# Registers filled once a chunk, and a second queue for the count matrix, in a graph kernel's three block sums

### What does this kernel compute?

```python
def gcn_layer(h, W, b):
    h = h @ W
    msg = norm[:, None] * h[row]
    agg = jax.ops.segment_sum(msg, col, num_segments=N)
    return agg + b
h = jax.nn.relu(gcn_layer(x, W1, b1))
h = jax.nn.relu(gcn_layer(h, W2, b2))
return gcn_layer(h, W3, b3)
```

### What does the change do?

The requests for quarters 1 and 3 of each chunk move from SyncE to ScalarE, which has no other work in this block. On VectorE one load fills 25 registers at the head of each chunk, ahead of the chunk's waits; before, each add read its own column just before its wait.

```diff
--- before.py
+++ after.py
@@ -1936,7 +1936,7 @@
         ring = c.sb("ring", [P, QUARTERS, QW], I16)
         bank = c.banks()
         loaded = [c.sem(f"loaded{i}") for i in range(QUARTERS)]
-        asked, turn, used, added = (c.sem(x) for x in ("asked", "turn", "used", "added"))
+        asked, asked_a, turn, used, added = (c.sem(x) for x in ("asked", "asked_a", "turn", "used", "added"))
 
         def over_pairs(eng, step):
             for i in range(2):
@@ -1948,14 +1948,25 @@
         with nc.Block() as block:
             @block.sync
             def _(sp):
-                def step(s, i):
+                def step(s, i, eng=sp):
                     chunk = s * 2 + i
-                    for q in range(QUARTERS):
-                        at_least(sp, used, (chunk - 1) * QUARTERS + q + 1)
-                        sp.sem_inc(asked, 1)
-                        sp.dma_start(ring[:, q, :], d["counts"][:, q, bass.ds(chunk * (CG // SUB), CG // SUB), :].rearrange("p u n -> p (u n)")
+                    for q in (0, 2):
+                        at_least(eng, used, (chunk - 1) * QUARTERS + q + 1)
+                        eng.sem_inc(asked, 1)
+                        eng.dma_start(ring[:, q, :], d["counts"][:, q, bass.ds(chunk * (CG // SUB), CG // SUB), :].rearrange("p u n -> p (u n)")
                                      ).then_inc(loaded[q], 16)
                 over_pairs(sp, step)
+
+            @block.scalar
+            def _(act):
+                def step(s, i, eng=act):
+                    chunk = s * 2 + i
+                    for q in (1, 3):
+                        at_least(eng, used, (chunk - 1) * QUARTERS + q + 1)
+                        eng.sem_inc(asked_a, 1)
+                        eng.dma_start(ring[:, q, :], d["counts"][:, q, bass.ds(chunk * (CG // SUB), CG // SUB), :].rearrange("p u n -> p (u n)")
+                                     ).then_inc(loaded[q], 16)
+                over_pairs(act, step)
 
             @block.tensor
             def _(pe):
@@ -1983,14 +1994,16 @@
             def _(v):
                 def step(s, i):
                     chunk = s * 2 + i
+                    v.load(firsts, k["block_i"][0:1, bass.ds(chunk * CG, CG)])
                     for b in range(CG):
                         g = chunk * CG + b
-                        base = v.value_load(k["block_i"][0:1, bass.ds(g, 1)], min_val=0, max_val=N - WA)
+                        base = v.snap(firsts[b], min_val=0, max_val=N - WA)
                         if b == 0:
                             v.wait_ge(used, (chunk + 1) * QUARTERS)
                         at_least(v, added, g)
                         nodes = agg[0:rows, bass.ds(base, WA)]
                         nc.vector.tensor_tensor(nodes, nodes, bank[i][0:rows, b * WA:(b + 1) * WA], ALU.add).then_inc(added, 1)
+                firsts = [v.alloc_register(f"dense{layer}_first{b}") for b in range(CG)]
                 over_pairs(v, step)
```

### Where does the old version spend its time?

How to read it: one execution, slowest core, us unless ns; L and a number is a source line. 1 busy time by engine, 2 the same in 40 slices (tenths; PEclk the granted TensorE clock), 3 DMA queues, 4 the chain that set the end, 5 groups by cost and what they waited for, 6 DMA issues and landing times. The chain is left out here.

```text
span 13047.7 us, 240819 instructions
## 1 busy us (share of the span) xinstructions
PE 9354.9 (72%) x53568; PEld 5308.0 (41%) x53568; DVE 8694.8 (67%) x20030; ACT 3754.5 (29%) x10332; POOL 6265.3 (48%) x6290
## 2 busy tenths in 40 slices
PE   0776676776677755588889999998834547998655
PEld 0444444444444444344444444444433224444423
DVE  5388888888888889899987676667686113111211
ACT  0355555555555530133332333233200000000000
POOL 0077777777777740377777777777700000000000
PEclk9988888888888876788875555555556778998776
DMA  3733333333333333222221111111134653553464
GB/s 127 192 95 97 96 97 93 97 97 96 97 97 97 93 108 111 67 75 75 77 62 44 43 44 44 43 44 43 40 131 182 265 235 131 194 196 118 184 271 180
DMA packets 1116005, 1460.04 MB, mean 112 GB/s; under 512 B 476529, under 2 KB 949850, under 8 KB 1061388
## 3 DMA queue, kind: packets, MB, share of 16 engines
q1 hardware_dynamic: 912710, 1365.28, 31.6%
q0 software_dynamic: 202624, 88.67, 3.1%
HBM read 1078.67 MB, written 374.33 MB: 111 GB/s over the span
## 5 line engine op out<-in xcount | busy, mean ns | idle before, releaser
L923 POOL DMA_INDIRECT table<-send_msg,send_idx x3125 | 3092.5, 990 | 1046.7 <-issue 900.5
L1288 POOL DMA_INDIRECT table<-send_msg,send_idx x3125 | 3065.0, 981 | 1051.7 <-issue 791.9
L961 PE MATMUL send_joined<-send_hot_k,send_hot_p 125*125 125x500 bf16 x5000 | 1423.0, 436 | 1185.7 <-ACT send_stage L1033 708.7
L1333 PE MATMUL send_joined<-fc_w,send_hT 49*128 49x320 f32 x6250 | 1977.9, 682 | 94.6 <-DVE send_prod L1489 93.3
L1993 DVE TENSOR_TENSOR aggT<-aggT,dense_bank 128x20 f32 x2400 | 422.7, 176 | 2202.1 <-DVE aggT L1993 1508.3
L1500 DVE TENSOR_REDUCE send_msg<-send_prod 128x32 f32<-128x640 f32 x1250 | 1225.6, 981 | 783.9 <-DMA table<-send_msg,send_idx 783.9
L1977 PE MATMUL dense_bank<-dense_ring,terms 125*64 125x500 fp8e4 x9600 | 1199.7, 409 | 648.0 <-DVE aggT L1993 618.7
L961 PEld LDWEIGHTS send_joined<-send_hot_k,send_hot_p 125*125 125x125 bf16 x5000 | 746.0, 158 | 1912.0 <-issue 1682.0
L1489 DVE TENSOR_TENSOR send_prod<-send_joined,send_xrow 128x640 f32<-128x640 f32 (+2 forms) x1430 | 1261.0, 882 | 125.9 <-issue 79.9
L1103 DVE TENSOR_SCALAR send_hot_k<-iota_k,send_keys 125x1000 bf16<-125x1000 f16 x2500 | 1271.1, 551 | 0.0
L1333 PEld LDWEIGHTS send_joined<-fc_w,send_hT 49*128 49x128 f32 x6250 | 1006.4, 285 | 631.0 <-issue 432.2
(11 more groups left out here) (301 smaller groups left out, 11656.0 us busy)
## 6 DMA issues: line engine op xcount, KB each, us to landing
dense_ring<-counts SPq DMA_DIRECT2D x384, 1562.5 KB
counts<-send_stage SPq DMA_DIRECT2D x160, 1250.0 KB, 5.9
bucket_planes<-table SPq DMA_DIRECT2D x200, 560.0 KB
table<-send_msg,send_idx POOLq DMA_INDIRECT x6250
send_prods<-products SPq DMA_DIRECT2D x3125, 30.6 KB
send_ea<-in_ea_t SPq DMA_DIRECT2D x1250, 72.0 KB
send_ea<-in_ea_t SPq DMA_DIRECT2D x1250, 48.0 KB
products<-products_stage SPq DMA_DIRECT2D x50, 937.5 KB
```

Source lines behind the costliest of these rows:

```text
L923: pool.indirect_dma_start(rows, bass.IndirectOffsetOnAxis(ap=idx[:, slot, t:t + 1], axis=0), msg[:, slot, t, at:msgw], None).then_inc(land ...
L961: mm = nc.tensor.matmul(block_ps[:, half, :], hot_p[:, half_slot, t, 0:QA], hot_k[:, half_slot, t, half * HALF:(half + 1) * HALF], start=( ...
L1288: pool.indirect_dma_start(rows, bass.IndirectOffsetOnAxis(ap=idx[:, slot, t:t + 1], axis=0), msg[:, slot, t, :], None).then_inc(landed[slo ...
L1333: nc.tensor.matmul(joined[:, t % 4 if narrow(s, odd) else t, 0:nin * nout], hT[own, slot, t // 2 * P:(t // 2 + 1) * P], w2[own, :], start= ...
```

### What were the times without the change?

| what | us |
|---|---|
| median of the runs | 13050.34 (13050.32 to 13052.34) |
| the profiled execution, its time | 13049.63 |
| its span | 13047.7 |
| layer 0: first matmul, last add | 9998.4, 10764.6 |
| layer 1: first matmul, last matmul | 10912.5, 11965.1 |
| layer 1: last add seen | 11988.95 |
| layer 2: first matmul, last add | 12215.5, 12973.2 |

### What did the forecast say?

VectorE's adds were taken to bound layers 0 and 2, TensorE layer 1. Savings of 275, 267 and about 11 us, together 553, gave 12,497 us, put at 12,510 for late or lower-clock chunks; range 12,460 to 12,660 us.

### Faster or slower?

Run time went down by 4.2%.

| what | before, us | after, us |
|---|---|---|
| median | 13050.91 (13050.32 to 13052.34) | 12507.95 (12503.92 to 12510.93) |
| layer 0: first request, first matmul, last add | 9992.16, 9998.4, 10764.6 | 9998.48, 10011.7, 10498.3 |
| layer 1: first request, first and last matmul, last add | 10906.33, 10912.5, 11967.9, 11988.95 | 10638.74, 10651.0, 11706.4, 11714.34 |
| layer 2: first request, first matmul, last add | 12209.40, 12215.5, 12973.2 | 11934.11, 11946.5, 12433.1 |

The ratio of after to before is 0.9584, with a 95% interval of 0.9567 to 0.9600: 543 us less. (Layer 1 runs two passes of matmuls a quarter. The 11965.1 us of the table before was the last matmul of the first pass; the 11967.9 us here is that of the second.)

What follows compares the result with a forecast made beforehand.

Steps and rivals of the forecast that it cites:

- A link falls to 0.3 to 0.5 us: VectorE's adds, layers 0 and 2: most of the 0.67 us idle is the read; a chunk of adds falls to 8 to 12 us.
- Then the next limit is DMA, 15.0 us a chunk: Layers 0 and 2 after the change: quarters arrive every 3.74 us, TensorE needs 2.90 us each, so transfers set the pace.
- A layer in 491 us, 275 and 267 us saved; 11 us in layer 1: Layers 0 and 2: 16 us first chunk, 465 us for 31 more, 10 us last adds; layer 1 loses about 11 us.
- The second queue raises no limit; I give it nothing: Requests for quarters on two queues: the 16 engines move the same bytes, so no gain or cost was put down.
- Some chunks will start late or at the lower clock: Reason given for putting the kernel at 12,510 us instead of the summed 12,497 us.
- The way to a slower kernel, a load that stands in the chain ahead of each chunk: VectorE: idle is semaphore and address work, and 64 loads cost 0.67 us or more each; about 13,095 us, chance slower 0.02.

### Why was the prediction right?

The forecast of 12,510 us met 12,507.95 us, and the main cause is the one it named: the read of the target column into a register, once ahead of each of the 2400 adds, was a link in the chain that set the pace of layers 0 and 2. That the number is met within 2 us is in part luck: the sum had terms that were wrong, told below, and they cancel. With the registers filled once a chunk and the requests left on one queue, the kernel took 12488.35 us, 562 us less than the 13050.78 us of before; with the second queue alone it took 13068.04 us, 17 us more. Reading each column twice in layer 2 lengthened a link from 0.85 to 1.49 us, so a second read costs 0.64 us. The Trainium skill, in "DMA: Bandwidth & Descriptors", section "Latency and other measured facts", gives a floor of about 600 ns for a `tensor_load`. In this trace the load alone has a record of 0.30 us, half of that; only with the register operations and the check behind it does a read come to 0.64 us.

**"A link falls to 0.3 to 0.5 us."** Right: 0.31 us. It was an estimate without a row behind it, and it rested on the guess that most of the 0.67 us idle was the read. The kernel with two reads bore it out, and the trace shows load, register operations and check filling the link. With them gone it was 0.54 us shorter.

**"Then the next limit is DMA, 15.0 us a chunk."** Right: 15.03 us between chunks, DMA share 1.01, 426 GB/s. In the kernel before, the first quarters of layer 0, before VectorE first held TensorE back, had come every 3.74 us and so had shown the next limit already. Cutting the bytes in layer 2 to three fifths made that layer 65 us shorter, so the transfers were what held it.

**A layer in 491 us, 275 and 267 us saved; 11 us in layer 1.** Measured 487 us, 280 and 271 us; 13 us. All within 5 us.

**"The second queue raises no limit; I give it nothing."** Half right, and the term of the sum that was wrong: nothing was put down, and it cost some 20 us (12507.95 against 12488.35 us with one queue). It raised no limit: with one queue the DMA share was 1.00 to 1.01 too. But it made each layer start later. TensorE needs the first quarter first, and that is asked for by SyncE. With two queues ScalarE's request came 0.5 us ahead of it; the first packet of SyncE's queue went out 4.4 us after its request instead of 1.0 us, and from then on the queues shared the DMA engines about half and half. No run had SyncE ask first, so that the order of the two requests is the reason is not shown. The first matmul came 12.3 to 13.2 us after the first request instead of 6.1 to 6.3 us. In layers 0 and 2 a part of this comes back, as the second quarter is then there too. From first request to last add the two-queue kernel took 4.5 us (layer 0) and 3.4 us (layer 2) longer than the one-queue kernel, and 5.0 us longer from first request to last matmul in layer 1, where TensorE never catches up: 13 us of the 20 us between the medians. The other 7 us lie outside these stretches and are not explained; the first request of layer 0, ahead of which the two kernels are the same, fell anywhere from 9987.65 to 9998.48 us in the profiled executions. The Trainium skill, in "DMA: Bandwidth & Descriptors", section "Issuing engines are not separate DMA queues", says that requests of all engines run on the same 16 DMA engines and interleave, and that more issuing engines save only issue time. The trace agrees: until the first matmul of layer 0 ScalarE's queue moved 2.88 MB and SyncE's 1.79 MB on the same engines, and the share with one queue was as high as with two.

**"Some chunks will start late or at the lower clock."** In the steady course they did not: the granted clock was 1.00 in both layers, with idle times of 0.86 us between the quarters. At the start of a layer it was lower, 0.84 from 10010 to 10040 us, but that cost little: the adds of the first three chunks of layer 0 start 15.7 and 15.5 us apart (10024.63, 10040.34 and 10055.85 us), 1.2 us more than at the steady pace. So the 13 us put on top of the sum of 12,497 us were for the wrong reason. They came out right in size by luck, because the queue, at which nothing was put down, made the three layers start 19 us later, while the savings were 11 us larger than in the sum.

**The way to a slower kernel, a load that stands in the chain ahead of each chunk.** It did not come to pass, but it was nearer than the sum allowed for. The forecast had 8 to 12 us for a chunk of adds and left out the load at its head, which it priced at 0.67 us or more. The load took 5.6 us in three chunks of four and 1.85 us in the fourth. With three fifths of the bytes in layer 2 VectorE set the pace there in place of the transfers, and needed 12.8 us a chunk on average, 13.6 to 13.8 us in those three. In the changed kernel the load hides under the wait of 7.3 to 7.5 us for TensorE. So the slack that is left is 1.2 to 1.5 us of 15 in three chunks of four, not 3 to 7 us.

### What carries over to other kernels?

Where an engine repeats a short operation at an address that it reads from memory, compare the start-to-start time with the operation's own: 0.18 us of work in a link of 0.85 us was the whole case, and filling a block of registers with one load ahead of the waits took 0.54 us off each link. Such a load has a price of its own, up to 5.6 us for 25 registers here, so see that it stands where the engine would wait anyway. To know what such a repair is worth, look for the next limit in the stretch where the old one does not yet bind, often the first microseconds of a stage: here two rows gave the new pace to within 0.1 us. A second request queue is no second path; where the consumer needs pieces in order and the DMA engines are full, it makes the first piece arrive later, by 6 to 7 us here.

### What did the runs show of the hardware?

- A read of one value from SBUF into a register on VectorE has a load of 0.30 us (297 to 334 ns, 2400 of them), then 0.19 us of register operations and a check of 0.02 us. One read made a link 0.54 us longer, since the add ran beside it, and a second one 0.64 us longer.
- One load of 25 registers took 1.84 to 1.88 us (0.07 us a register) in every fourth chunk and 5.58 to 5.63 us (0.22 us a register) in the others, in this fixed order in each of three layers. The columns of a chunk begin 100 bytes behind those of the chunk before, so only every fourth chunk begins at a multiple of 16 bytes in the table. All 96 loads fit this as the reason, but no run moved the table, so it is not shown.
- With two requests 0.5 us apart on two queues, the later one's first packet went out 4.4 us after it (3.8 us in the kernel with the second queue alone), instead of 1.0 us.
- Requests with three fifths of the bytes in a quarter moved 299 GB/s at a DMA share of 0.83, where full ones moved 426 GB/s at 1.01: 360 against 422 GB/s for a share of one. Leaving out packets under 512 B, of which both have 11%, their packets were under 8 KB and those of the full ones over 8 KB; whether this is the reason was not tried.
